# A two-layer deformable convolution network on one core: source rows, tile shapes, shares of GpSimd and a filtered convolution changed

## The diff under test

- Sampling: all taps use six source rows. For the three middle taps each 64x128 matmul is split in two of 64x64, one for each pixel row of the tile, whose window starts a row later for the odd pixel row; the row positions stored by the offsets stage are shifted to match (two operations per strip).
- Sampling: 16 of 36 sums are on GpSimd instead of 12; the row weights are packed by six.
- Sampling: the bias of the output is folded into the stored residual, and VectorE adds that residual to max(PSUM, -bias) straight from PSUM, at step 9 of the next strip in place of 16; ScalarE's ReLU pass and its tile are gone.
- Norm1: the convolution is done by minimal filtering in pairs of rows (four mixes of input rows, 12 matmuls of 256 columns per strip, four sums for the output), and VectorE's work is ordered anew.

```diff
-                            ins = nc.vector.tensor_tensor(x_arm[:, px], arm[:, px], x_in[:, j, px], ALU.add)
+                            ins = nc.vector.scalar_tensor_tensor(x_arm[:, px], arm[:, px], b_dcn[:], x_in[:, j, px], ALU.add, ALU.add)
...
                     nc.vector.scalar_tensor_tensor(flat(ym[:, j, 1]), flat(rel[:]), 0.0, flat(mask[:]),
-                                                   ALU.max, ALU.mult).then_inc(ym_out, 1)
+                                                   ALU.max, ALU.mult)
+                    same, below = ym[:, j, 0, GK // 3:2 * GK // 3], ym[:, j, 0, 2 * GK // 3:GK]
+                    nc.vector.tensor_scalar(same, same, odd_row[:], None, ALU.subtract)
+                    nc.vector.tensor_scalar(below, below, 2.0, None, ALU.subtract).then_inc(ym_out, 1)
...
 
...
 XBUF = 3
 SBUFS = 4
 HALVES = 2
 ROW_OPS = 5
-FIRST_PIECE = 1
+FIRST_PIECE = 5
 
 
 def pool_sums(s, slow):
-    return not slow and s % 3 == 0
-
...
+
+ADDS = {NEAR: (True, False, True)}
...
+                        ky = s // GP // 3 - 1
+                        if not slow and ky == 0:
+                            pe.sem_inc(spare, 1)
                         for t in range(TILES):
-                            r0 = first + (0 if slow else t)
                             for h in range(2):
                                 own = slice(h * W, (h + 1) * W)
-                                out = ps_s[:, l % 3, h, t, 0:count * CPG].rearrange("p (r c) -> p r c", c=CPG)
-                                ins = nc.tensor.matmul(out, tent[own, l % 3, t * 128:(t + 1) * 128],
-                                                       fx[own, j, r0:r0 + count, g:g + CPG], start=True, stop=True)
+                                at = lambda px: ps_s[px, l % 3, h, t, 0:count * CPG].rearrange("p (r c) -> p r c", c=CPG)
+                                if slow or ky != 0:
+                                    r0 = first + (0 if slow else t)
+                                    ins = nc.tensor.matmul(at(slice(0, C)), tent[own, l % 3, t * 128:(t + 1) * 128],
+                                                           fx[own, j, r0:r0 + count, g:g + CPG], start=True, stop=True)
+                                    continue
+                                for odd in range(2):
+                                    px, r0 = slice(odd * W, (odd + 1) * W), odd + t
+                                    ins = nc.tensor.matmul(at(px), tent[own, l % 3, t * 128 + odd * W:t * 128 + (odd + 1) * W],
+                                                           fx[own, j, r0:r0 + count, g:g + CPG], start=True, stop=True)
                         ins.then_inc(s_ps, 1)
...
@@ -1026,10 +1053,7 @@
...
-                    nc.scalar.activation(pa[:, :, r], ym[:, j, 0], ACT.Abs, bias=win_tab[:, r:r + 1]).then_inc(abs_s, 1)
-
-                def tail(src):
...
-                        if not slow and s == 20 and not (opens and item == 0):
+                        if not slow and s == 16 and not (opens and item == 0):
...
+            nc.vector.tensor_scalar(floor[:], b_dcn[:], -1.0, None, ALU.mult).then_inc(floor_s, 1)
...
                 def add_arm(st):
-                    dve.wait_ge(act_s, st + 1)
+
+
+                    if slow:
+                        dve.wait_ge(total_s, (GENERAL + 1) * st + GENERAL + 1)
+                    else:
+                        dve.wait_ge(o_ps, K * st + K)
                     dve.wait_ge(arm_ld, 16 * st + 16)
                     dve.wait_ge(x1_st, 16 * st + 16)
-                    nc.vector.tensor_tensor(x1[:], act_out[:], x_arm[:], ALU.add).then_inc(x1_s, 1)
+                    src = total if slow else ps_o
+                    nc.vector.scalar_tensor_tensor(x1[:], src[:], floor[:], x_arm[:], ALU.max, ALU.add).then_inc(x1_s, 1)
                     dve.wait_ge(x1_s, st + 1)
                     dve.sem_inc(arm_free, 1)
+                    if not slow:
+                        dve.sem_inc(o_free, 1)
                     nc.vector.bn_stats(x1_stats[:, ds(st, 1)].rearrange("p a k -> p (a k)"), x1[:]).then_inc(stat_s, 1)
...
-                        if not slow and l % STEPS == 16 and not (opens and l < STEPS):
+                        if not slow and l % STEPS == 9 and not (opens and l < STEPS):
                             add_arm(items * i + l // STEPS - 1)
...
+            dve.wait_ge(w_in, 16 * 4)
+            nc.vector.tensor_tensor(w_outer[:], w1[:, 0:3], w1[:, 6:9], ALU.add).then_inc(filters_s, 1)
+            dve.wait_ge(filters_s, 1)
+            nc.vector.tensor_tensor(w_plus[:], w_outer[:], w1[:, 3:6], ALU.add).then_inc(filters_s, 1)
+            nc.vector.tensor_tensor(w_minus[:], w_outer[:], w1[:, 3:6], ALU.subtract).then_inc(filters_s, 1)
+            dve.wait_ge(filters_s, 3)
+            nc.vector.tensor_scalar(w_plus[:], w_plus[:], 0.5, None, ALU.mult).then_inc(filters_s, 1)
+            nc.vector.tensor_scalar(w_minus[:], w_minus[:], 0.5, None, ALU.mult).then_inc(filters_s, 1)
...
+            def mix(st, j, s):
+
+
+                dve.wait_ge(y_ps, st + 2)
+                own = h1[:, j, ROWS * s:ROWS * s + ROWS + 2].rearrange("p (i t) w -> p t i w", t=2)
+                e0, e1, o0, o1 = own[:, 0, 0:4], own[:, 0, 1:5], own[:, 1, 0:4], own[:, 1, 1:5]
+                for m, (a, b, op) in enumerate(((e0, e1, ALU.subtract), (o0, e1, ALU.add),
+                                                (e1, o0, ALU.subtract), (o0, o1, ALU.subtract))):
+                    ins = nc.vector.tensor_tensor(mixed[:, s % 2, m], a, b, op)
+                ins.then_inc(mixed_s, 1)
...
+                for j in range(2):
+                    n = 2 * i + j
+
+                    def combine(s):
+
+
+                        st, b = STRIPS * n + s, s % 2
+                        dve.wait_ge(shared_s, st + 1)
+                        if s == 0:
+                            dve.wait_ge(y1_stored, n + 1)
+                            dve.sem_inc(spare, 1)
+                        nc.vector.tensor_tensor(even[:, b], shared[:, b], ps_y[:, b, 0], ALU.add)
+                        nc.vector.tensor_tensor(odd[:, b], shared[:, b], ps_y[:, b, 3], ALU.subtract).then_inc(sums_s, 1)
+                        if s + 2 < STRIPS:
+                            mix(st + 2, j, s + 2)
+                        dve.wait_ge(sums_s, st + 1)
+                        out = y1[:, j, s].rearrange("p (i t w) -> p t i w", t=2, w=W)
+                        own_rows = lambda t: t.rearrange("p (i w) -> p i w", w=W)
+                        nc.vector.tensor_tensor(out[:, 0], own_rows(even[:, b]), own_rows(ps_y[:, b, 2]), ALU.add)
+                        nc.vector.tensor_tensor(out[:, 1], own_rows(odd[:, b]), own_rows(ps_y[:, b, 2]), ALU.subtract).then_inc(y1_s, 1)
+
+                    def stats(s):
+                        st = STRIPS * n + s
+                        dve.wait_ge(y1_s, st + 3)
                         dve.sem_inc(spare, 1)
                         nc.vector.bn_stats(y1_stats[:, ds(st, 1)].rearrange("p a k -> p (a k)"), y1[:, j, s]).then_inc(stat_s, 1)
+
+                    mix(STRIPS * n, j, 0)
+                    mix(STRIPS * n + 1, j, 1)
+                    for s in range(STRIPS):
+                        combine(s)
+                        if s:
+                            stats(s - 1)
+                        if j == 0 and s == STRIPS // 2:
+                            normalize(1)
+                    stats(STRIPS - 1)
...
                     for s in range(STRIPS):
+                        pe.wait_ge(mixed_s, STRIPS * n + s + 1)
                         pe.wait_ge(y1_s, STRIPS * n + s + 1)
-                        for t in range(9):
-                            rows = h1[:, j, ROWS * s + t // 3:ROWS * s + t // 3 + ROWS, t % 3:t % 3 + W]
-                            ins = nc.tensor.matmul(ps_y[:, s % 4], w1[:, t], rows, start=(t == 0), stop=(t == 8))
+                        for m, w in enumerate((w1[:, 0:3], w_plus, w_minus, w1[:, 6:9])):
+                            for x in range(3):
+                                ins = nc.tensor.matmul(ps_y[:, s % 2, m], w[:, x], mixed[:, s % 2, m, :, x:x + W],
+                                                       start=(x == 0), stop=(x == 2))
...
-                        act.wait_ge(y_ps, STRIPS * n + s + 1)
-                        act.wait_ge(stat_s, STRIPS * n + s + 1)
-                        if s == 0:
-                            act.wait_ge(y1_stored, n + 1)
-                        nc.scalar.activation(y1[:, j, s], ps_y[:, s % 4], ACT.Identity, bias=b1[:]).then_inc(y1_s, 1)
+                        act.wait_ge(y_ps, STRIPS * n + s + 4)
+                        act.wait_ge(y1_s, STRIPS * n + s + 1)
+                        nc.scalar.activation(shared[:, s % 2], ps_y[:, s % 2, 1], ACT.Identity, bias=b1[:]).then_inc(shared_s, 1)
```

More of the change, by code:

```diff
@@ L157, in _ @@
             dve.sem_inc(x_used, 2)
+            dve.wait_ge(w_in, 112)
             with dve.Fori(0, B // 2) as i:
@@ L261, in _ @@
         def _(pe):
```

(82 more changed lines are left out.)

52 lines of the change are left out of this document (24 added, 28 removed).

## What the kernel has to compute

```python
# layer 0, f = GN(x)
feat_up = resize(feat_s, bilinear, 64x64)
feat_arm = w_fsm @ (f * (1 + sigmoid(w_atten @ mean(f))))
om = conv3x3(w_off @ concat(feat_arm, 2 * feat_up), w_cm) + b_cm   # 8 groups x 9 taps x (y, x, mask)
# modulated deformable conv, 8 groups of 16 channels, 9 taps, bilinear sampling of feat_up
out = einsum(sampled(feat_up, off_y, off_x) * sigmoid(mask), w_dcn) + b_dcn
x = x + relu(out) + feat_arm
# layer 1, f = GN(x)
d_out = deform_conv3x3(f, conv3x3(f, w_off1) + b_off1, w_d) + b_d    # 9 taps, all channels
out = relu(BN(conv3x3(f, w1) + b1))
out = BN(conv3x3(out, w2) + b2)
x = x + relu(d_out + out)
```

## The kernel as it stood

| what | before |
| --- | --- |
| median of 3 runs | 8857.85 us |
| the profiled execution, by its own time | 8850.01 us |
| its span in the profile | 8848.4 us |
| mean granted TensorE clock | 0.892 |
| PE busy | 7150.5 us (81%) |
| VectorE (DVE) busy | 6812.1 us (77%) |
| ScalarE (ACT) busy | 5005.2 us (57%) |
| GpSimd (POOL) busy | 5064.5 us (57%) |

### Its profile

One profiled execution on the slowest core, in us unless ns is written; L12 is line 12 of the kernel. 1 busy time (PEld: TensorE's weight loads), 2 busy tenths in 40 slices (PEclk: granted clock), 3 DMA queues, 4 the chain that ended last, 5 costly groups with the idle time before them and its releaser, 6 DMA issues. The chain is left out here.

```text
span 8848.4 us, 176962 instructions
## 1 busy us (share of the span) xinstructions
PE 7150.5 (81%) x51825; PEld 4480.6 (51%) x51825; DVE 6812.1 (77%) x13929; ACT 5005.2 (57%) x9632; POOL 5064.5 (57%) x5911
## 2 busy tenths in 40 slices
PE   6799799998989898998989899477777777777770
PEld 2588677776767666776767544122222222222220
DVE  7677699999999999999999511377777777777773
ACT  3222288888888888888888521244444444444441
POOL 1100166666666666666666511377777777777770
PEclk8899899999999998999999899788888888888885
DMA  5422287887877787877778577777777777777778
GB/s 215 133 71 71 81 185 175 180 181 169 181 177 171 172 178 169 181 176 172 179 171 178 154 218 199 190 230 228 229 230 230 227 230 228 230 229 227 229 225 319
DMA packets 659301, 1684.71 MB, mean 190 GB/s; under 512 B 77735, under 2 KB 85671, under 8 KB 648367
## 3 DMA queue, kind: packets, MB, share of 16 engines
q1 hardware_dynamic: 404575, 819.38, 39.1%
q0 software_dynamic: 226384, 806.38, 31.1%
q10 hardware_dynamic: 27648, 50.34, 1.5%
HBM read 1425.35 MB, written 250.46 MB: 189 GB/s over the span
## 5 line engine op out<-in xcount | busy, mean ns | idle before, releaser
L987 PE MATMUL s_ps_s<-s_fx,s_tent 64*128 64x96 f32 x36864 | 2555.6, 288 | 417.2 <-DVE s_prodp L1153 198.8
L987 PEld LDWEIGHTS s_ps_s<-s_fx,s_tent 64*128 64x128 f32 x36864 | 2303.9, 196 | 1071.8 <-ACT s_tent L1049 749.7
L1656 POOL DMA_INDIRECT f_got<-table,f_index x2312 | 2276.4, 985 | 744.2 <-issue 727.4
L1733 DVE SCALAR_TENSOR_TENSOR f_samp<-f_got,f_wts,f_samp 128x128 f32<-128x128 f32 x6912 | 1975.8, 348 | 631.1 <-ACT f_samp L1590 572.9
L914 POOL TENSOR_TENSOR s_prodp<-s_prodp 128x128 f32<-128x128 f32 (+1 forms) x1792 | 1236.3, 690 | 1198.7 <-DVE s_prodp L1153 981.1
L1044 ACT ACTIVATE s_dist<-s_px,s_jcol 128x512 f32<-128x512 f32 x2304 | 1622.0, 704 | 361.4 <-DVE s_x L1127 299.8
L1153 DVE TENSOR_TENSOR s_prod<-s_ps_s,s_roww 128x768 f32<-128x768 f32 (+1 forms) x1536 | 1480.2, 995 | 128.8 <-PE s_ps_s L987 125.5
L1049 ACT ACTIVATE s_tent<-s_dist 128x512 f32<-128x512 f32 x2304 | 1424.3, 618 | 178.5 <-PE s_ps_s L987 177.1
L1166 DVE TENSOR_REDUCE s_samp<-s_prod 128x128 f32<-128x768 f32 (+1 forms) x1536 | 1516.6, 988 | 0.0
L1590 ACT ACTIVATE f_samp<-f_got,f_wts 128x128 f32<-128x128 f32 x2312 | 738.3, 390 | 1224.4 <-DMA f_got<-table,f_index 1184.6
L1546 PE MATMUL f_ps_t<-f_ident,f_samp 128*128 128x128 f32 x2304 | 422.3, 312 | 687.3 <-DVE f_samp L1733 686.8
(11 more groups left out here) (189 smaller groups left out, 7030.2 us busy)
## 6 DMA issues: line engine op xcount, KB each, us to landing
s_px<-px_pos SPq DMA_DIRECT2D x1152, 512.0 KB, 6.8
table<-n_turned POOLq DMA_DIRECT2D x64, 1024.0 KB, 25.6
f_got<-table,f_index POOLq DMA_INDIRECT x2312, 3.8
o_win<-off SPq DMA_DIRECT2D x66, 330.0 KB, 3.0
f_win<-h SPq DMA_DIRECT2D x65, 330.0 KB, 5.5
s_fx<-fx SPq DMA_DIRECT2D x128, 160.0 KB, 7.4
f_y<-y SPq DMA_DIRECT2D x64, 320.0 KB, 4.3
ym_pos<-o_ym POOLq DMA_DIRECT2D x65, 288.0 KB, 2.4
```

The lines of the kernel that those rows point to most:

```text
L987: ins = nc.tensor.matmul(out, tent[own, l % 3, t * 128:(t + 1) * 128], fx[own, j, r0:r0 + count, g:g + CPG], start=True, stop=True)
L1656: pool.indirect_dma_start(got[:, g, t], None, table, bass.IndirectOffsetOnAxis(index[:, j, q:q + 1], 0)).then_inc(got_ld[g], 16)
L1733: ins = nc.vector.scalar_tensor_tensor(out, src, w, out, ALU.mult, ALU.add)
```

## Forecast, written ahead of the run

The prediction took VectorE to bound sampling, with PE close behind, and PE to bound the norm stage. Its sum was 8858 - 120 (sampling) - 100 (norm) + 8 (offsets) = 8646, say 8645 us, range 8430 to 8900.

## On the chip

Run time stayed within half a per cent, down by 0.24%.

The changed kernel takes 8832.97 us (median of 20 runs, 8802.62 to 8854.05) against 8848.6 us for the kernel before (20 runs): a ratio of 0.9976, interval [0.9964, 0.9987]. It is 0.24% faster, where 2.4% was forecast: a real gain, but too small to count as faster at 2%, and the prediction gave "same" a chance of 0.05.

The account below looks back on a forecast made before the run.

Parts of the forecast that it names:

- VectorE bounds and falls by some 7.5 us a strip: Sampling: VectorE bounds, PE follows closely; fewer wide operations, moved sums and a PSUM residual add bring VectorE to about 51 us.
- from 40 us to roughly 50: Sampling: GpSimd's work per strip, with four sums more and narrower row work.
- Middle steps of 1.5 us on PE: Sampling: a 64x64 middle-tap step, taken between 1 us (four tiles together) and 1.86 (two); a middle tap costs 7.8 us.
- A strip of 59 us, 120 us less: Sampling: a strip goes from 60.9 to 59 us, 120 us less over 64 strips.
- Norm1 gives 100 us: Norm stage, PE-bound: matmuls save up to 2.6 us a strip, counted as 1.6 for the table's stores; 64 x 1.6.
- Offsets, 8 us more: Offsets stage: two small operations per strip add about 8 us.
- Slower if the 64x64 tiles run two at a time and changing the tile shape drains PE: Sampling: middle steps of 2.1 us, strips of 67 us, kernel about 9150 us; chance of slower 0.17.

## Afterwards

### Why the prediction was wrong

**The main cause.** The change did free the bounding engine, as forecast, and lost the gain in sampling to two waits, one that grew and one that is new. The larger: GpSimd computes the next strip's row weights in ten pieces, one behind each of ten sums, and the change moved the first piece from behind the second to behind the sixth of a strip's sums. With the first piece back behind the second sum and all else of the change kept, the kernel took 8571.5 us against 8857.7 before (ratio 0.9684); with it behind the fourth, 8550.4 (0.9653); as changed, 8833.0 (0.9976). That is 2.9 to 3.2%, about 260 to 285 us. The smaller: the 64x64 matmuls double TensorE's instructions in the middle taps, and they are not fetched in time; with 64x128 matmuls there the kernel took 8687.3 us, 146 less. With the start at the fourth sum and 64x128 matmuls together it took 8404.7 us, 428 less, the sum of the two (283 + 146 = 429). With less idle time PE's granted clock rose too, from 0.92 in sampling as changed to 0.97.

**"VectorE bounds and falls by some 7.5 us a strip" (a strip is 8 rows, 64 of them in all): right.** Its busy share went from 94 to 82% of 2600 us. A strip took 61.3 us before (3924.5 / 64) and 61.9 after, so VectorE's part of it was 57.7 and then 50.6 us, 7.1 us less. The residual add fell from 2025 to 741 ns once one operand came from PSUM. The Trainium skill ("GPSIMD Engine Reference", section Specifications) says that GpSimd shares its SBUF interface with VectorE, with contention for instructions with two SBUF inputs. The trace of the kernel before agrees. The residual adds, both operands in SBUF, took 2.0 to 2.3 us each while GpSimd was at work, 63 of 64; the last, when GpSimd had nothing left to do, took 0.69 us:

```profile
4993.25 0.69 DVE L1127 TENSOR_TENSOR s_x<-s_actout,s_xarm 128x512 f32<-128x512 f32 x1 [3.28 <-ACT s_actout L1032]
```

So did 64 adds of the same shape from two SBUF tiles in the prepare stage, where GpSimd does no arithmetic: 685 ns each. With one operand from PSUM the add takes 741 ns beside a busy GpSimd.

**GpSimd "from 40 us to roughly 50" a strip, with nothing added for it: the step that failed.** The total was small enough: 1808.7 of 2600 us busy, 43 us a strip. What the prediction put at nothing was the time by which that work must end. It gave GpSimd's total and passed over the changed start. In a strip of 36 steps the pieces now begin behind the sum of step 11 and end behind that of step 31. In the timeline of one strip the first piece starts at 2958.67 us and the last ends at 2995.02. That is 36.4 us, 3.4 of them waits for VectorE's products, where twenty steps take 20 x 61.9 / 36 = 34.4 us: GpSimd has next to no slack between the two and runs late.

```profile
2958.67 0.91 POOL L900 TENSOR_SCALAR s_pb<-s_pa 128x864 f32<-128x864 f32 x1
```

ScalarE's first absolute value of the next strip waits for the last piece (166 us of 2600), the tent weights that PE multiplies stand behind it in ScalarE's queue, and PE and VectorE follow. Where the last piece stands goes with the wait: behind step 31, 166 us; in the kernel before, behind step 30 with 27 steps to spread the pieces over, 56 us; with the start at the fourth or the second sum, behind step 27 or 22, none. Those two kernels thus win back the kernel before's 56 us as well.

**"Middle steps of 1.5 us on PE" (a step of the three middle taps): wrong in size and in kind, the second step that failed.** The forecast took a time between all four tiles at once (1 us) and two at a time (1.86 us). They all overlap: 32 instructions of 64x64 take 0.89 us, or 0.87 as the second of two steps in a row, where sixteen of 64x128 add 0.89. What cost time was absent from the sum: PE idle 172 us of 2600 with nothing to wait for, once cut off at the 77th of 96 instructions. With full tiles the gaps fell to 37 us. With the 64x64 tiles kept and the position loads at a quarter of their bytes, the DMA share fell from 0.74 to 0.23 and the gaps to 67 us. Of the 65 stops over 0.7 us in the middle of a line's matmuls, 62 end 1.2 to 1.7 us after a packet of the instruction queue q8 has landed (6% of arbitrary instants do), so they are waits for instructions. The Trainium skill ("Runtime: NRT & Kernel Launch", section Instruction fetch mechanics) says that each engine's sequencer refills its instruction memory through a DMA queue of its own, and that this is hidden because instructions issue more slowly than they arrive. The profile lists two instruction queues, which moved 7.42 and 4.10 MB, against 5.83 and 2.77 before: instructions do come through DMA queues here, though two queues do not show one for each engine. The second half does not hold here, with bursts of 64 instructions (32 loads, 32 matmuls) in 0.89 us beside busy DMA engines. That all four tiles work at once agrees with the Trainium skill's "TensorEngine Tiling (Array Packing)", section Tiling Modes.

**"A strip of 59 us, 120 us less" in sampling: wrong.** Sampling took 37 us more. The number lay between two errors: the engines' work would have allowed 55.2 us a strip, as the kernel with both losses undone showed (though it has 64x128 matmuls in the middle taps), and the waits made it 61.9. That the measured time lies within the range of 8430 to 8900 us is luck: neither wait was in the forecast.

**"Norm1 gives 100 us": direction right, size not; it gave 60.** A strip in which PE runs on takes 5.62 us in place of 8.16 (for example from transpose to transpose, 5204.16 to 5209.78 us), 64 x 2.54 = 163 us. PE's busy time in norm1 did fall from 533.9 to 387.4 us. But PE then waited for VectorE, and VectorE for the stores. In the timeline of norm1, where VectorE normalizes the next image in the midst of one,

```profile
5223.36 2.97 DVE L1348 TENSOR_SCALAR n_h<-n_x,n_own 128x4096 f32<-128x4096 f32 x1 [20.65 <-POOLq L1479]
...
5229.41 2.90 PE L1406 MATMUL n_ps_y<-n_mixed,n_w 128*128 128x256 f32 x6 [19.02 <-DVE n_y L1373]
```

the buffer of the next image is released by GpSimd's queue at L1479, behind the table stores, and the DMA share of the stage rose from 0.76 to 0.84. VectorE's wait there is not new: it was 135 us in all before and is 58 after. New is that PE's matmuls take VectorE's mixes and sums and so stand still with it: PE waited 110 us for VectorE in the stage (57.0 + 53.2), against 28 before. The idle time costs twice: right after the gap six matmuls take 2.90 us (granted clock 0.53 from 5229.4 to 5234.6 us), later ones 1.46 us (1.00 from 5234.6 to 5237.0), at or near TensorE's levels of 1.2 and 2.4 GHz, and the granted clock of the stage is 0.83 against 0.92 before. The forecast held back over a third of the 2.6 us a strip for the stores; nearly two thirds did not come. No run separates these causes: a different order of the stores, or of VectorE's work, was not tried.

**"Offsets, 8 us more": sampling began 3.1 us later** (1088.3 against 1085.2 us), so the term was small and too high.

**"Slower if the 64x64 tiles run two at a time and changing the tile shape drains PE": did not happen.** The stage came out a little longer, but with a middle step of 0.89 us rather than 2.1, and a change of shape shows no gap: 64x128 matmuls that start at 3012.56 us and take 2.03 are followed by 64x64 ones at 3014.52.

### What to carry to other kernels

When work is moved to an engine with room, check the deadline of each piece in the strip, not only the total: a late start of ten small operations cost some 260 to 280 us here on an engine at 70%, since an in-order queue passes one wait on to the tent weights, the matmuls and the products behind it. Count instructions as well as columns when matmuls are split into small tiles, above all beside heavy DMA. And when the freed engine's idle time rises while no engine is full, look in the waits for the rows that do not point back into the loop: here there were two, the row weights and the issue gaps, and undoing each gave gains that added.

### What the runs showed of the hardware

- Four 64x64 float32 tiles overlap: a step of 32 matmul instructions of 96 columns takes 0.89 us, and two in a row 1.76; a step of sixteen of 64x128 takes 1.14 us, and two in a row 2.03.
- PE can stop in the middle of a step for up to 5.84 us with no semaphore in play, and goes on 1.2 to 1.7 us after a 16384-byte packet of an instruction queue has landed (62 of 65 stops). PE's issue gaps before the 64x64 matmuls went from 172 to 67 us of 2600 when the DMA share fell from 0.74 to 0.23.
- A 128x512 float32 add on VectorE from two SBUF tiles took 2.0 to 2.3 us while GpSimd was at work and 0.69 us when it was idle; with one of the two in PSUM it took 741 ns beside a busy GpSimd.
- After an idle stretch of 2.44 us a step of 64x128 matmuls took 2.02 us in place of 1.14, at a granted clock of 0.52.
